# Two-block fused transformer kernel: the last chunk's feed-forward layers at 512 columns, and its final normalization split between ScalarE and VectorE

### What does this kernel compute?

```python
def ffn(x):                                    # x: tokens x 128, weights w are -1, 0 or 1
    h = silu((x @ w1.T) * s1) * ((x @ w2.T) * s2)   # gated layer, 128 -> 512
    h = gelu((h @ h1.T) * sh1)                      # first hidden layer, 512 -> 512
    h = gelu((h @ h2.T) * sh2)                      # second hidden layer
    return (h @ w3.T) * s3                          # last layer, 512 -> 128: z
...
x = x + layernorm(attention(layernorm(x)))
x = x + layernorm(ffn(layernorm(x)))                # z_hat = (z - mean) * rstd; out = z_hat + x
```

### What does the change do?

The last chunk's gated layer, first hidden layer, and the first three blocks of its second hidden layer take all 512 columns at once. In the first hidden layer the first two output blocks are accumulated together, input by input. The last block of the second hidden layer and the last layer remain in halves, in a new order. The last layer of the chunk before goes to bank 4, its z is turned into bank 7, and VectorE reads it there, where before ScalarE copied it to a buffer. At the end, VectorE writes the negated mean, ScalarE adds it to z, and one VectorE instruction per tile multiplies by the root and adds the residual. The wait for silu ahead of the first hidden layer is for one block less, in every chunk.

```diff
@@ -160,6 +159,7 @@
         mv = {n: sb(f"mv_{n}", [P, TILES, 2]) for n in NORMS}
         arg = {n: sb(f"arg_{n}", [P, 2 * TILES]) for n in NORMS}
         rstd = {n: sb(f"rstd_{n}", [P, 2 * TILES]) for n in NORMS}
+        minus_mean = sb("minus_mean", [P, TILES])
 
 
 
...
@@ -178,8 +178,8 @@
         B_SAME0, B_TURN_REST = 0, 5
         half, rest = slice(0, ROW), slice(ROW, CHUNK)
 
-        B_LAST_Z, B_Z = 3, 1
-
+        B_Z = 1
+        to_bank4 = (slice(0, CHUNK), range(TILES), 4)
 
         vec_in, att_in, x_loaded, res_loaded = sem("vec_in"), sem("att_in"), sem("x_loaded"), sem("res_loaded")
         x1_loaded, x_rest_in = sem("x1_loaded"), sem("x_rest_in")
...
@@ -432,7 +433,7 @@
                         weigh(bank[b0 + b][:, s], at + m * P, x1t_hi[:, s], x1t_lo[:, s], True, True,
                               with_lo).then_inc(done, 1)
 
-            def hidden_layer(f, at, hi, lo, hi_set, lo_set, done, blocks, with_lo, part):
+            def hidden_layer(f, at, hi, lo, hi_set, lo_set, done, blocks, with_lo, part, by_input=False):
 
                 s, tiles, b0 = part
 
...
@@ -441,7 +442,16 @@
                                  k == 0, k == KF - 1, with_lo)
 
                 early = [m for m in blocks if m < (2 if part is WHOLE else 1)]
-                if early:
+                if early and by_input:
+
+                    for k in range(KF):
+                        pe.wait_ge(hi_set, KF * f + k + 1)
+                        pe.wait_ge(lo_set, KF * f + k + 1)
+                        for m in early:
+                            last = product(m, k)
+                            if k == KF - 1:
+                                last.then_inc(done, 1)
+                elif early:
                     for k in range(KF - 1):
                         pe.wait_ge(hi_set, KF * f + k + 1)
                         pe.wait_ge(lo_set, KF * f + k + 1)
...
@@ -459,20 +469,21 @@
                             last = product(m, k)
                         last.then_inc(done, 1)
 
-            def first_hidden_layer(f, with_lo, part=WHOLE, blocks=range(KF)):
+            def first_hidden_layer(f, with_lo, part=WHOLE, blocks=range(KF), by_input=False):
                 if 0 in blocks:
-                    pe.wait_ge(silu_set, KF * f + KF)
+                    pe.wait_ge(silu_set, KF * f + KF - 1)
                     pe.wait_ge(h0_set, KF * f + KF - 1)
-                hidden_layer(f, H1, h0_hi, h0_lo, h0_hi_set, h0_lo_set, h1_ps, blocks, with_lo, part)
+                hidden_layer(f, H1, h0_hi, h0_lo, h0_hi_set, h0_lo_set, h1_ps, blocks, with_lo, part, by_input)
 
             def second_hidden_layer(f, with_lo, part=WHOLE, blocks=range(KF)):
                 hidden_layer(f, H2, g1_hi, g1_lo, g1_hi_set, g1_lo_set, h2_ps, blocks, with_lo, part)
 
-            def last_layer(f, blocks, with_lo, part=WHOLE):
+            def last_layer(f, blocks, with_lo, part=WHOLE, h=0):
+
                 s, tiles, b0 = part
                 for k in blocks:
-                    pe.wait_ge(g2_hi_set, KF * f + k + 1)
-                    pe.wait_ge(g2_lo_set, KF * f + k + 1)
+                    pe.wait_ge(g2_hi_set, KF * f + k + 1 + (h if k == KF - 1 else 0))
+                    pe.wait_ge(g2_lo_set, KF * f + k + 1 + (h if k == KF - 1 else 0))
                     last = weigh(bank[b0 + B_LAST][:, s], W3 + k * DIM, g2_hi[:, k, s], g2_lo[:, k, s],
                                  k == 0, k == KF - 1, with_lo)
                 if KF - 1 in blocks:
...
@@ -568,7 +579,7 @@
                     second_hidden_layer(f, with_lo, WHOLE, [KF - 1])
                     if ahead:
                         project_gate(i + 1, [0])
-                    last_layer(f, range(KF - 1), with_lo)
+                    last_layer(f, range(KF - 1), with_lo, WHOLE if ahead else to_bank4)
                     if ahead:
                         project_v(i + 1, range(TILES // 2))
                         last_layer(f, [KF - 1], with_lo)
...
@@ -584,24 +595,23 @@
                 ffn_and_attention(CHUNKS - 1, False)
 
                 (fa, a), (fb, b) = HALVES
+                f = CHUNKS - 1
                 pe.wait_ge(x1t_hi_set, CHUNKS)
                 pe.wait_ge(x1t_lo_set, CHUNKS)
+                gated_layer(f, with_lo, WHOLE, range(1))
+                last_layer(f - 1, [KF - 1], with_lo, to_bank4)
+                gated_layer(f, with_lo, WHOLE, range(1, KF))
                 pe.wait_ge(y_att_set, CHUNKS)
-                gated_layer(fa, with_lo, a, range(KF // 2))
-                last_layer(CHUNKS - 2, [KF - 1], with_lo)
-                gated_layer(fa, with_lo, a, range(KF // 2, KF))
-                turn_z(CHUNKS - 2, range(TILES), B_LAST_Z)
-                gated_layer(fb, with_lo, b, range(1))
-                pe.wait_ge(z_copied, 1)
-                gated_layer(fb, with_lo, b, range(1, 2))
-                first_hidden_layer(fa, with_lo, a, range(KF // 2))
-                gated_layer(fb, with_lo, b, range(2, KF))
-                first_hidden_layer(fa, with_lo, a, range(KF // 2, KF))
-                first_hidden_layer(fb, with_lo, b)
-                second_hidden_layer(fa, with_lo, a)
-                second_hidden_layer(fb, with_lo, b)
-                last_layer(fa, range(KF), with_lo, a)
-                last_layer(fb, range(KF), with_lo, b)
+                turn_z(f - 1, range(TILES), B_TOK)
+                first_hidden_layer(f, with_lo, by_input=True)
+                second_hidden_layer(f, with_lo, WHOLE, range(KF - 1))
+                pe.wait_ge(z_hat_set, CHUNKS - 1)
+                second_hidden_layer(f, with_lo, a, [KF - 1])
+                second_hidden_layer(f, with_lo, b, [KF - 1])
+                last_layer(f, range(KF - 1), with_lo, a)
+                last_layer(f, [0], with_lo, b)
+                last_layer(f, [KF - 1], with_lo, a)
+                last_layer(f, range(1, KF), with_lo, b, 1)
                 for f, (s, tiles, b0) in HALVES:
                     turn_z(f, tiles, b0 + B_Z)
 
...
@@ -670,11 +680,11 @@
                     act.activation(silu_t[:, m, s], bank[b0 + 2 * m % 4][:, s], ACT.Silu,
                                    scale=col(C_S1 + m)).then_inc(silu_set, 1)
 
-            def gelus(f, ps_done, scale, hi, hi_set, part=WHOLE, blocks=range(KF)):
+            def gelus(f, ps_done, scale, hi, hi_set, part=WHOLE, blocks=range(KF), h=0):
 
                 s, tiles, b0 = part
                 for m in blocks:
-                    act.wait_ge(ps_done, KF * f + m + 1)
+                    act.wait_ge(ps_done, KF * f + m + 1 + h)
                     act.activation(gelu_t[:, m, s], bank[b0 + m][:, s], ACT.Gelu,
                                    scale=col(scale + m))
                     act.activation(hi[:, m, s], bank[b0 + m][:, s], ACT.Gelu,
...
@@ -764,19 +774,23 @@
             with act.Fori(2, CHUNKS - 1) as i:
                 step(i)
             step(CHUNKS - 1, ahead=False)
-            (fa, a), (fb, b) = HALVES
-            silu_w1(fa, a, range(KF // 2))
-            scale_z(CHUNKS - 2)
-            silu_w1(fa, a, range(KF // 2, KF))
-            act.wait_ge(z_tok_ps, CHUNKS - 1)
-            act.copy(flat(z_tok), bank[B_LAST_Z][:, :]).then_inc(z_copied, 1)
-            silu_w1(fb, b)
-            for f, part in HALVES:
-                gelus(f, h1_ps, C_SH1, g1_hi, g1_hi_set, part)
-            for f, part in HALVES:
-                gelus(f, h2_ps, C_SH2, g2_hi, g2_hi_set, part)
+            f = CHUNKS - 1
+            silu_w1(f, WHOLE, range(KF // 2))
+            scale_z(f - 1, to_bank4)
+            silu_w1(f, WHOLE, range(KF // 2, KF))
+            gelus(f, h1_ps, C_SH1, g1_hi, g1_hi_set)
+            gelus(f, h2_ps, C_SH2, g2_hi, g2_hi_set, WHOLE, range(KF - 1))
+            for h, (_, part) in enumerate(HALVES):
+                gelus(f, h2_ps, C_SH2, g2_hi, g2_hi_set, part, [KF - 1], h)
             for f, part in HALVES:
                 scale_z(f, part)
+            act.wait_ge(out_ready, CHUNKS - 1)
+            for h, (f, (s, tiles, b0)) in enumerate(HALVES):
+                act.wait_ge(minus_mean_set, h + 1)
+                for t in tiles:
+                    last = act.activation(z_hat[:, t, :], bank[b0 + B_Z][:, cols(t)], ACT.Identity,
+                                          bias=minus_mean[:, t:t + 1])
+                last.then_inc(z_centred, 1)
 
 
         @block.vector
...
@@ -928,17 +942,16 @@
                 dve.tensor_tensor(h0_lo[:, m, s], h0[:, m, s], h0_hi[:, m, s].bitcast(F32),
                                   ALU.subtract).then_inc(h0_lo_set, 1)
 
-            def gated_layer(f, part=WHOLE, first_is_made=False):
-                if not first_is_made:
-                    gated_product(f, 0, part)
+            def gated_layer(f, part=WHOLE):
+                gated_product(f, 0, part)
                 for m in range(1, KF):
                     gated_product(f, m, part)
                     low_h0(f, m - 1, part)
                 low_h0(f, KF - 1, part)
 
```

(57 more changed lines are left out.)

### What does the profiler show before the change?

One profiled execution on the slowest core, in us unless ns is written; L12 is line 12 of the kernel. 1 busy time (PEld: TensorE's weight loads), 2 busy tenths in 40 slices (PEclk: granted clock), 3 DMA queues, 4 the chain that ended last, 5 costly groups with the idle time before them and its releaser, 6 DMA issues.

```text
span 287.2 us, 4873 instructions
## 1 busy us (share of the span) xinstructions
PE 275.5 (96%) x1529; PEld 234.1 (82%) x1529; DVE 238.2 (83%) x713; ACT 196.0 (68%) x310; POOL 109.3 (38%) x117
## 2 busy tenths in 40 slices
PE   7999799999999999999999999999999999999990
PEld 3789688888888888888888888898888888778990
DVE  3889889978899699987999698997899597868844
ACT  2788257974597765975597855975589745686980
POOL 5254461614325362515416263324516053103501
PEclk9999999999999999999999999999999999999996
DMA  5769200000201020010201020010200010000101
GB/s 151 235 250 353 86 2 0 29 8 12 62 0 37 2 73 0 0 37 0 73 0 37 0 73 1 0 37 0 73 0 0 0 49 25 0 2 0 40 0 41
DMA packets 14925, 12.83 MB, mean 45 GB/s; under 512 B 928, under 2 KB 13216, under 8 KB 14912
## 3 DMA queue, kind: packets, MB, share of 16 engines
q1 hardware_dynamic: 13392, 9.33, 10.6%
q0 software_dynamic: 864, 2.88, 3.0%
q10 hardware_dynamic: 656, 0.46, 0.5%
HBM read 10.57 MB, written 2.10 MB: 44 GB/s over the span
## 4 chain that ended last, share of the span: by engine, by line
PE 89%; DVE 5%; ACT 3%; issue 1%; POOL 0%; DVEq 0%; POOLq 0%; ACTq 0%
PE bank L421 26%; PE bank L422 25%; PE bank L394 10%; PE bank L404 5%; PE bank L362 3%; PE bank L369 2%; PE bank L376 2%; PE bank L490 2%; PE bank L344 1%; PE bank L342 1%; PE bank L343 1%; PE bank L412 1%; PE bank L356 1%; PE bank L354 1%; PE bank L355 1%; PE bank L322 1%
## 5 line engine op out<-in xcount | busy, mean ns | idle before, releaser
L678 ACT ACTIVATE gelu_t<-bank,vec 128x512 f32<-128x512 f32 (+1 forms) x72 | 47.0, 652 | 40.1 <-PE bank L422 39.4
L421 PE MATMUL bank<-h_hi,ffn_hi 128*128 128x512 f32 (+1 forms) x180 | 66.0, 375 | 0.0
L422 PE MATMUL bank<-h_lo,ffn_hi 128*128 128x512 f32 (+1 forms) x180 | 64.6, 367 | 0.0
L421 PE MATMUL bank<-g_hi,ffn_hi 128*128 128x512 f32 (+1 forms) x144 | 52.0, 370 | 0.0
L422 PE MATMUL bank<-g_lo,ffn_hi 128*128 128x512 f32 (+1 forms) x144 | 51.3, 366 | 0.0
L670 ACT ACTIVATE silu_h<-bank,vec 128x512 f32<-128x512 f32 (+1 forms) x36 | 23.0, 641 | 28.9 <-PE bank L422 28.9
L1132 POOL TENSOR_TENSOR rstd_x<-arg_x,minus_half 128x4 f32<-128x4 f32 (+1 forms) x17 | 21.8, 1286 | 47.1 <-DVE arg_x L792 34.9
L421 PEld LDWEIGHTS bank<-h_hi,ffn_hi 128*128 128x128 f32 x180 | 34.0, 189 | 6.1 <-issue 1.4
L422 PEld LDWEIGHTS bank<-h_lo,ffn_hi 128*128 128x128 f32 x180 | 34.0, 189 | 4.7
L1162 POOL TENSOR_SCALAR h_hi<-silu_h 128x512 fp32r<-128x512 f32 (+1 forms) x36 | 26.4, 734 | 22.5 <-DVE silu_h L922 22.5
L421 PEld LDWEIGHTS bank<-g_hi,ffn_hi 128*128 128x128 f32 x144 | 27.2, 189 | 4.5 <-issue 0.4
(11 more groups left out here) (136 smaller groups left out, 556.8 us busy)
## 6 DMA issues: line engine op xcount, KB each, us to landing
ffn<-in_ffn_w SPq DMA_DIRECT2D x5, 512.0 KB, 5.5
ffn_hi<-in_ffn_w POOLq DMA_DIRECT2D x5, 512.0 KB, 5.3
x_in<-in_x SPq DMA_DIRECT2D x7, 256.0 KB, 2.6
x_res<-in_x SPq DMA_DIRECT2D x7, 256.0 KB, 2.8
out_x<-y_out SPq DMA_DIRECT2D x7, 256.0 KB, 2.4
att<-in_att_w SPq DMA_DIRECT2D x1, 320.0 KB, 5.0
ffn<-in_ffn_w SPq DMA_DIRECT2D x1, 256.0 KB, 7.0
ffn_hi<-in_ffn_w POOLq DMA_DIRECT2D x1, 256.0 KB, 6.9
```

The source lines that it names most:

```text
L421: pe.matmul(ps, ffn_hi[:, w], hi, start=start, stop=False)
L422: return pe.matmul(ps, ffn_hi[:, w], lo, start=False, stop=stop)
L678: act.activation(gelu_t[:, m, s], bank[b0 + m][:, s], ACT.Gelu, scale=col(scale + m))
```

### How long did it take before?

| what | before |
|---|---|
| device time, median of 3 runs | 289.48 us |
| the profiled execution's own time | 288.99 us |
| its span | 287.2 us |
| TensorE matmul busy | 275.5 us (96%) |
| VectorE busy | 238.2 us (83%) |
| ScalarE busy | 196.0 us (68%) |
| GpSimd busy | 109.3 us (38%) |
| chain that ended last, share of TensorE | 89% |
| chain that ended last, share of VectorE | 5% |
| first silu of the last chunk begins (ScalarE, behind a table load of 1.28 us) | 256.68 us |
| last result written by VectorE | 283.92 us |
| granted TensorE clock, mean | 0.992 |

### What did the forecast say?

It took the last chunk as bound by TensorE plus a serial VectorE tail: 289.5 less 1.9 us for TensorE's earlier end and 0.7 for the tail gives 286.9 us, range 286.0 to 288.2.

### Faster or slower?

The kernel needs nearly the same time, 0.39% less.

| | before | after |
|---|---|---|
| device time, median of 22 runs each | 289.35 us (288.09 to 292.84) | 288.36 us (286.76 to 290.0) |
| ratio after / before | | 0.9961, 95% interval 0.9946 to 0.9976 |
| profiled execution, its own time | 288.99 us | 287.17 us |
| its span | 287.2 us | 285.0 us |
| x1 of the last chunk begins to be normalized (VectorE) | 250.40 us | 249.85 us |

The kernel is faster by 0.39%, 0.7 to 1.6 us (289.35 x 0.0024 and x 0.0054), where 2.6 us were forecast.

The account below looks back on a forecast made before the run.

Parts of the forecast that it names:

- TensorE ends 1.9 us earlier: Last chunk, TensorE: 72 wide matmuls replace 144, saving 1.05 us; idle about 1.1 us against 2.0 of stalls.
- Going by input leaves little idle time: Last chunk's first hidden layer: taken by input, it leaves TensorE idle about 1.1 us, against 2.0 of stalls.
- The end saves 0.7 us on VectorE: Tail: z centred beforehand by ScalarE leaves two operations of about 0.28 us behind the root, less 0.1 for negated means.
- Sum: 289.5 - 1.9 - 0.7: Whole kernel: 289.5 us less 1.9 for TensorE's earlier end and 0.7 for the VectorE tail gives 286.9 us.
- The rival named beforehand: Last chunk: VectorE and GpSimd chain starves by-input first layer, last gelu late; 3 us more stalls, about 290; slower 0.04.

### Why was the prediction right in direction and wrong in size?

The main cause of the gain is TensorE's shorter work on the last chunk. Put in alone, without the new end, the layers at 512 columns took 287.86 us where the kernel before took 289.69 (ratio 0.9928, 0.9901 to 0.9955). The largest part of the shortfall is the last store: the new end (ScalarE centres z, VectorE scales it and adds the residual in one instruction) writes the result 0.5 us sooner, and the store of it lands no sooner, since what looks like one DMA engine's share of it queues behind an instruction fetch that TensorE makes after its last work. Put in alone, the new end took 289.90 us against 289.69 (ratio 1.0019, 0.9988 to 1.0050). What the fetch costs is shown for the span of the profile; for the device time of the changed kernel it is not (last point).

Point by point, with the landing for the time from the end of the last result written by VectorE to the end of the span:

- **TensorE ends 1.9 us earlier.** Right mechanism, slightly small: from the start of the last chunk's first gated product to that of its last product, 23.83 us became 22.13 to 22.21. Wide matmuls came 0.2270 us apart (23 steps from 267.63 to 272.85 us), so 72 of them save 1.0 us against twice 0.1205, where 1.05 was forecast. The other 0.7 us are stalls, an estimate by what the matmuls leave of the stretch: some 1.9 us before and 1.2 after. There 0.9 was forecast.
- **Going by input leaves little idle time.** Right: with the first two blocks of the first hidden layer taken one after the other the stretch was 22.79 us, 0.6 longer, of which the first block's visible wait is 0.56.
- **The end saves 0.7 us on VectorE.** It saved 0.49 us at the last write (4.83 to 4.34 us after the start of the last product): the two scale-and-add operations took 0.61 us, 0.05 more than forecast, and stood 0.33 us waiting for the root, which took 0.85 us where it had taken 0.69.
- **The step that failed: "Sum: 289.5 - 1.9 - 0.7".** It takes what VectorE saves at its last write as saved at the end, as if the store behind it cost the same wherever it falls. The landing went from 3.28 to 3.82 us (4.05 in a second profile). With the branch over a second path of TensorE's program removed (that path is never taken with these weights), so that no fetch falls on the stores, the landing was 2.20 us in the kernel before and in the changed one alike, and the 2.19 us gained at the last write were there at the end of the span. In the five profiles of kernels with the branch and one or both parts of the change, the fetch comes 4.3 to 4.5 us after TensorE's last transposes begin (4.0 in the kernel before). With the wide layers alone, whose VectorE work at the end is the old one, it does so too, only 0.4 us behind the last write, where it is 0.8 to 1.0 with the new end. So it moves with TensorE and not with VectorE, and in all five the span ends 1.5 to 1.6 us after the fetch does: making VectorE faster only brings the second store forward until it lies under the fetch. In the kernel before the fetch lay across the first store.
- **What stays open.** The time outside the span, which the trace does not divide, was 2.17 us by the median of 22 runs of the changed kernel, and 1.81 by that of 31 runs before; with the wide layers alone it was 1.86, with the new end alone 1.92. These 0.35 us are lost too, and no run shows to what. With it the account closes: 1.70 for TensorE and 0.49 for VectorE, less 0.54 for the landing and 0.35 outside the span, is 1.3 us, inside the measured 0.7 to 1.6. Without the branch, though, the device times do not show the 2.19 us: the kernel before took 288.84 us (7 runs, 288.39 to 289.55) and the changed one 288.24 (12 runs, 286.66 to 290.94), a difference within their scatter. The time outside the span was 1.75 to 1.86 us in the one and 2.26 to 3.51 in the other. So the device time lost to the fetch is shown for the kernel before (290.30 to 288.84 us when the branch went) and not for the changed one. In the profile of the changed kernel without the branch an instruction fetch is on record near 286.2 us, behind the end of its span at 284.6, as in no other profile, which may be a clue and is not a proof.

The rival named beforehand, a first layer starved by the chain through VectorE and GpSimd for 3 us more, did not come: from VectorE's first gated product (256.85 us) to its last operation of that layer (262.86) the chain took 6.0 us, as forecast, and the layer taken by input ran beside it.

On instruction fetches the Trainium skill, page "Runtime: NRT & Kernel Launch", section "Instruction fetch mechanics", says that they come in blocks of 16 KiB through a DMA queue that the sequencer drives, and that a taken branch to a place outside the window forces one. The trace agrees: at the end of the changed kernel it has packets of 0.02 MB on a queue of their own, two of them from the start of TensorE's last branch on, which holds TensorE's queue for 3.58 us, and none within the span without the branch. On the landing the Trainium skill, page "DMA: Bandwidth & Descriptors", section "Why a DMA increments its semaphore by 16 and not by 1", says that each engine reports by itself once its own data are there, so a store is done when its slowest engine is. The trace agrees: in the changed kernel 17 of the last store's 272 packets came only behind the fetch, one sixteenth of them, and the store landed 3.4 us after its issue, against 1.8 without a fetch.

### What carries over to other kernels?

Take the end of a kernel to the landing of its last store, and look at what else is in the DMA queues there: work saved ahead of the store counts only if the store then finds its engines free. A branch at the end of TensorE's program, even over code that never runs, put an instruction fetch here on one of those engines at a time set by TensorE's own end; the two kernels here lost 1.1 and 1.6 to 1.85 us of span to it. Check such a loss in the device time as well: in the changed kernel no gain clear of noise came there when the branch was taken out. And in comparing single profiles, measure from a point behind the start: here most of the 0.55 us between two executions was there by the first store.

### What did the runs show of the hardware?

- A single instruction fetch of 16 KB took 0.96 us where it lay mostly in a gap between the stores, and 1.46 to 1.63 us where it lay over one.
- Two stores of 128 KB, 0.9 us apart, landed 1.8 us after issue without a fetch near them; with one across the second, that one landed 3.4 us after issue; with one across the first, 1.1 us ahead of the second, they landed 2.7 and 2.8 us after issue.
- At a granted clock of 1.00 in these stretches a matmul of 512 columns cost 0.2264 us in a steady row of the kernel before and 0.2270 in one of the changed kernel; two of 256 cost 0.241: 14 ns more for the split.
